# Moving the swap masks of a VectorE sorting network from PSUM to SBUF

### What is the reference?

```python
for i in range(weight.shape[0]):                       # five rounds
    m = h @ weight[i]
    msgs = m[src] * edge_attr[:, None]
    agg = jax.ops.segment_sum(msgs, dst, num_segments=n_nodes)
    h = gru_cell(agg, h, w_ih, w_hh, b_ih, b_hh)
```

### What was edited?

In the second piece the mask of each step goes to the buffer `m.D[n % 4]` in SBUF instead of one of three PSUM banks, and the predicated copy reads it there. With four buffers the wait for an earlier swap reaches one step further back. The first piece is as before: its masks are made by ScalarE, in PSUM.

```diff
@@ def edges_order
     if m.second:
-        masks, _ = like(PS[:, 4 + n % NMASK, :], old)
-        if n >= NMASK:
-            v.wait_ge(*s["swapped"](n - NMASK + 1))
+        masks, _ = like(m.D[n % NK], old)
+        if n >= NK:
+            v.wait_ge(*s["swapped"](n - NK + 1))
         for (a, b), k in zip(old, masks):
             ins = v.tensor_tensor(k, a, b, ALU.is_gt)
         ins.then_inc(s["mask"].sem, 1)
@@ def edges_swap
     old, _ = halves(m.W[where][buf][0:P], C, kind, block)
     new, _ = halves(m.W[where][1 - buf][0:P], C, kind, block)
-    masks, mask = like(PS[:, 4 + n % NMASK, :].bitcast(I32), old)
+    masks, mask = like((m.D[n % NK] if m.second else PS[:, 4 + n % NMASK, :]).bitcast(I32), old)
     v.wait_ge(*s["mask"](n + 1))
     v.wait_ge(*s["copied"](n + 1))
```

### Where does the old version spend its time?

How to read it: one execution, slowest core, us unless ns; L and a number is a source line. 1 busy time by engine, 2 the same in 40 slices (tenths; PEclk the granted TensorE clock), 3 DMA queues, 4 the chain that set the end, 5 groups by cost and what they waited for, 6 DMA issues and landing times.

```text
span 5528.4 us, 62945 instructions
## 1 busy us (share of the span) xinstructions
PE 4163.2 (75%) x17066; PEld 2610.6 (47%) x17066; DVE 2731.5 (49%) x6537; ACT 1669.9 (30%) x3661; POOL 2304.9 (42%) x2646
## 2 busy tenths in 40 slices
PE   3111305577999999999999779487777776998798
PEld 2010102234545555555445338276666664776564
DVE  7898102223464345353222322665555557888535
ACT  5333100000010000000000321476666665887221
POOL 3677777772000000000000101677777775887124
PEclk8555657788999999999999889799888987999797
DMA  9910304565421322322322324577787774888423
GB/s 360 376 35 1 133 27 144 174 221 169 147 95 70 132 95 70 132 95 72 127 95 85 117 91 134 165 240 237 233 244 237 241 239 139 273 272 268 159 65 118
DMA packets 383965, 874.47 MB, mean 158 GB/s; under 512 B 87682, under 2 KB 187917, under 8 KB 356370
## 3 DMA queue, kind: packets, MB, share of 16 engines
q1 hardware_dynamic: 253154, 695.43, 35.7%
q0 software_dynamic: 76816, 147.75, 10.3%
q10 hardware_dynamic: 53664, 27.26, 1.7%
HBM read 582.98 MB, written 287.26 MB: 157 GB/s over the span
## 4 chain that ended last, share of the span: by engine, by line
PE 50%; POOL 26%; issue 10%; DVE 8%; DMA 5%; ACT 1%; DVEq 0%; POOLq 0%; SPq 0%; ACTq 0%
PE PS L1145 20%; POOL adjacency_more L619 10%; POOL mem L2067 10%; POOL adjacency L619 5%; PE PS L2545 5%; PE PS L1171 3%; PE PS L1173 3%; DMA mem<-gat_rows,mem 2%; PE PS L2978 2%; PE PS L1715 2%; PE PS L2998 2%; PE PS L1553 2%; PE PS L1179 2%; PE PS L1176 2%; PE PS L2110 1%
## 5 line engine op out<-in xcount | busy, mean ns | idle before, releaser
L1145 PE MATMUL PS<-mem 128*128 128x512 f32 (+1 forms) x3500 | 1392.0, 558 | 404.5 <-DVE mem L1284 400.6
L1145 PEld LDWEIGHTS PS<-mem 128*128 128x128 f32 x3500 | 636.2, 196 | 1123.5 <-issue 777.2
L2067 POOL DMA_INDIRECT mem<-gat_rows,mem x832 | 818.2, 983 | 260.9 <-issue 238.5
L1330 POOL TENSOR_TENSOR mem<-mem 128x256 f32<-128x256 f32 x25 | 20.2, 842 | 1758.7 <-DMA mem<-x 1758.5
L619 POOL DMA_INDIRECT adjacency_more<-mem x526 | 555.5, 1056 | 174.0 <-issue 174.0
L1215 ACT ACTIVATE mem<-PS 128x512 f32<-128x512 f32 (+1 forms) x35 | 19.1, 545 | 1673.7 <-PE PS L1145 1673.7
L2110 PE MATMUL PS<-mem 128*128 128x256 bf16 x2496 | 384.0, 294 | 122.7 <-issue 110.8
L2148 ACT ACTIVATE mem<-PS,mem 128x256 f32<-128x256 f32 x832 | 424.7, 561 | 29.5 <-DVE mem L2175 15.7
L2545 PE MATMUL PS<-mem 128*128 128x264 f32 x1660 | 387.2, 390 | 29.0 <-DVE mem L2575 25.3
L265 PE MATMUL PS<-mem 106*128 106x106 f32 (+4 forms) x446 | 90.8, 352 | 391.9 <-DVE mem L431 269.8
L2102 PE MATMUL PS<-mem 128*128 128x128 f32 x1664 | 275.4, 292 | 127.1 <-DMA mem<-gat_rows,mem 126.2
(11 more groups left out here) (437 smaller groups left out, 6945.2 us busy)
## 6 DMA issues: line engine op xcount, KB each, us to landing
mem<-adjacency SPq DMA_DIRECT2D x150, 1280.0 KB, 5.4
gathered_rows<-mem SPq DMA_DIRECT2D x416, 264.0 KB
mem<-gathered_rows SPq DMA_DIRECT2D x208, 528.0 KB, 4.7
adjacency<-mem SPq DMA_DIRECT2D x56, 800.0 KB, 19.3
adjacency_more<-mem SPq DMA_DIRECT2D x56, 800.0 KB, 20.6
mem<-adjacency_more SPq DMA_DIRECT2D x30, 1280.0 KB, 13.5
adjacency<-mem SPq DMA_DIRECT2D x30, 1280.0 KB, 11.4
mem<-edge_slots ACTq DMA_DIRECT2D x26, 1024.0 KB
```

The lines of the kernel that those rows point to most:

```text
L1145: ins = t.matmul(PS[:, f, 0:n], lhsT=h[:, b, f * 128:(f + 1) * 128], rhs=m.pan[i % NPAN][:, j, 0:n], start=(b == 0), stop=(b == NB - 1))
L2067: g.indirect_dma_start(m.Dg[i % RING][:, k, j, :], None, HD[:, :], bass.IndirectOffsetOnAxis(ap=L.idxD[:, c:c + 1], axis=0)).then_inc(s[f" ...
```

### How long did it take before?

| what | value |
|---|---|
| median of 3 runs | 5529.73 us (5527.22 to 5535.55) |
| the profiled execution | 5529.73 us, span 5528.4 us |
| busy over the span | PE 75%, DVE (VectorE) 49%, POOL (GpSimd) 42%, ACT (ScalarE) 30% |
| first-piece scatters, line 619 | 256, from 178.7 to 559.2 us; 957 ns shortest, 1116 ns median |
| second-piece scatters, line 619 | 526, from 560.5 to 1288.7 us; 957 ns shortest, 962 ns median |
| idle time of POOL between two scatters | 0.30 us |
| 180 to 240 us | DVE busy 59.84 us, 34 scatters |
| 240 to 300 us | DVE busy 52.87 us, 42 scatters |
| 360 to 420 us | DVE busy 56.04 us, 42 scatters |

### What was expected?

It took GpSimd's first-piece scatters, not VectorE's sort, to bound the kernel. Some 25 to 30 scatters made later at 1.26 us each add about 35 us, all on the path: 5564 us, range 5526 to 5650.

### Faster or slower?

Slower: a run takes 1.0% more time than it did.

The changed kernel takes 5584.69 us (median of 4 runs, 5548.74 to 5592.78) against 5531.41 us before: ratio 1.0105, 95% interval 1.0078 to 1.0134. It is some 53 us slower. The profiled execution of it took 5588.75 us, span 5587.4 us, 59.0 us above the span before. All 24 executions of it on record lie between 5548.74 and 5613.68 us, with a median of 5589.5 us; the four runs of the comparison are among them.

A forecast was written before the change was run, and what follows sets the result against it.

The forecast's parts named there:

- The path: Second piece's sort: the chain runs through GpSimd's 256 first-piece scatters, not the sort; the last is issued at 559.2 us.
- VectorE's own savings: Second piece's sort: about 150 compares, writing SBUF instead of PSUM at nine ns less each, save 1.4 us, hidden.
- The other side: Predicated copy leaves GpSimd alone and takes some 50 ns less; sort ends 5 to 8 us sooner, time 5525 us.
- free window: Predicated copy, 868 ns per step: with two SBUF inputs it no longer lets a scatter run in its free 0.96 us.
- The prediction's sum: First-piece scatters during the second sort: some 25 to 30 made later at 1.26 us each, about 35 us on the path.
- the first 28 steps as unaffected: Start of the second piece's sort: already one scatter per step, the 1.66 us scatters, so nothing is lost there.
- one scatter per step of 1.95 us: Wide layout, 98 steps (191 us): scatters slow from one per 1.48 us to one per step, 98 instead of 129.
- The case that no scatter ever gets in between back-to-back instructions: Second piece's sort: scatters can't slip between back-to-back compares, some 100 are pushed back, time near 5650 us.

### Why was the prediction right in direction and low in size?

The forecast was 5564 us; the changed kernel took 5584.69 us, against 5531.41 us before. The scatters of each kernel, counted from the timelines by the layout that VectorE was working in (the mean us of one in brackets), are what the steps are judged by. Besides the profiled execution of 5588.75 us there is a second trace of the changed kernel, of an execution of 5565.78 us; it differs in a lower bound on two waited-for values only. The first 28 steps of the second piece's sort run in the wide layout without a turn.

| stretch | before | after the change, first trace | after the change, second trace |
|---|---|---|---|
| first 28 steps, 180 to 236 us | 32 (1.46) | 13 (4.14) | 37 (1.22) |
| wide layout (106 x 640), 236 to 521 us | 111 (1.18) | 99 (1.38) | 95 (1.46) |
| transposed layout (128 x 530), 236 to 521 us | 85 (1.08) | 69 (1.39) | 65 (1.47) |
| all up to 521 us | 229 | 184 | 199 |
| span of the kernel | 5528.4 us | 5587.4 us | 5564.4 us |

(The row "all" also has the one to three scatters from before 180 us.)

**The main cause.** With the mask in SBUF the predicated copy has two SBUF inputs, like the three instructions around it, and the scatters that GpSimd issues meanwhile lose the one long instruction of a step during which nothing held them up. They lie on the path that sets the end. With only that read moved to SBUF the kernel took 5568.28 us against 5527.49 us before, ratio 1.0094 (1.0068 to 1.0120), and with only the compare's write moved there it took 5529.86 us, ratio 1.0008 (0.9998 to 1.0017). Both of these leave out the swap of the weights: the mask that they read is always zero.

**The path.** The prediction said that the first piece's scatters, not VectorE's sort, hold the end, and that delay on them passes on whole. Right: their busy time grew by 61.4 us and the span by 59.0 us; in the second trace by 40.0 and 36.0 us. And with a VectorE copy of two elements added to each step of the changed kernel, the sort ended 10.7 us later, while the kernel took 5570.27 us, not more than the 5584.69 us without it.

**VectorE's own savings.** The prediction gave 1.4 us, hidden. Right: the compare went from 496 to 485 ns, the predicated copy from 868 to 873 ns. The other side that the prediction named, a predicated copy 50 ns faster that leaves GpSimd alone, met neither half.

**The mechanism.** The prediction said that the copy would stop being a free window. Right: a scatter that starts some 0.4 us into a predicated copy of 106x640 took 0.96 us before (17 of 17) and takes 1.25 to 1.27 us after (12 of 12); with only the read moved it takes 1.25 or 1.26 us (17 of 17), with only the write moved 0.95 to 0.97 us (20 of 20). The Trainium skill, "SBUF — State Buffer", section "Who interferes with whom", says that a VectorE instruction with two SBUF inputs contends with a GpSimd instruction that reads SBUF; this case agrees, by the 1.25 us against 0.96. The same section reports that `tensor_tensor` didn't stall DMA issue in its probe; here it does: a scatter that began in a compare with two SBUF inputs took 1.18 us instead of 0.96 already in the kernel before. The measurement decides. The compare in which that scatter began (at 325.77 us) is this row of the kernel before:

```profile
325.63 0.49 DVE L440 TENSOR_TENSOR PS<-mem 106x320 f32<-106x320 f32 x1
```

**The size: the terms that failed.** The prediction's sum was 25 to 30 scatters fewer during the sort, at 1.26 us each, 35 us, all of them in the wide layout. The profiled execution lost 45, and 45 times 1.26 is 57 us of the 59. The 25 to 30 don't follow from the prediction's own rates: it counted all 98 wide steps, and then said that the first 28 lose nothing. The other 70, at one scatter per 1.95 us instead of per 1.48 us, lose 22, which is 28 us. And three terms were sized wrongly:

- It took the first 28 steps as unaffected, since they ran at one scatter per step before. In the first trace they lost 19 of 32: single scatters took 6.13, 8.21, 9.58 and 17.43 us (a jam). In the second they lost none (37 against 32). Of the two traces' difference this is the largest part, 24 scatters fewer in the first trace, of which its later stretches gave 8 back; that it also makes the spread of the executions without a trace, 5548.74 to 5613.68 us, is likely and not shown. When the filling of the second matrix with zeros, which runs at that time, was put off until after these steps, a scatter of 19.80 us came all the same, so these transfers are not its cause.
- It left the transposed layout out. That lost 16 and 20 of 85. There too the predicated copy had been the free window: all 17 scatters that started in one took 0.96 us before, and after the change the 22 that did took 1.01 to 3.17 us, none of them its free time. The copies of line 433, with one SBUF input and mostly small, stand in this layout before and after and don't replace it.
- In the later wide steps it expected one scatter per step of 1.95 us. They came every 1.38 + 0.30 = 1.68 us (first trace), since a scatter can still slip in where one VectorE instruction follows another; they lost 12 and 16. This error went the other way and hid part of the first two. The trace of the kernel before already had it: between 180 and 521 us, 41 of its delayed scatters ended 0.90 to 0.94 us after one instruction with two SBUF inputs had followed another (line 431 behind 430, or 440 behind 431), the same time as others behind the start of a predicated copy.

Without a jam, in the second trace, the loss was 30 scatters and 36 us. That this equals the prediction's 35 us is luck, since it is made up of other parts. The typical execution, near 5585 to 5590 us, is above that. The case that no scatter ever gets in between back-to-back instructions, 100 of them pushed back, didn't come.

**What stays open.** Why a scatter slips in at some boundaries between two instructions with two SBUF inputs and not at others, and so what starts a jam, isn't settled. With the read alone moved the kernel took 40.8 us more than the kernel before on the same chip; with the whole change, on another chip, 61.1 us more than the kernel before there. The intervals of the two ratios, 1.0068 to 1.0120 and 1.0094 to 1.0130, overlap, so whether the write adds something on top of the read was not shown either way.

### What carries over to other kernels?

Before an operand moves from PSUM to SBUF to save a bank or a few nanoseconds, ask which VectorE instructions then have two SBUF inputs, and whether GpSimd is issuing indirect DMAs meanwhile: if those are on the path, the free stretches between such instructions are worth more than VectorE's own time. In the profile, compare the duration of a GpSimd issue that starts inside each kind of VectorE instruction; a shortest and a median that differ, and a maximum of several VectorE instructions, are the sign. When a stretch without any free instruction is unavoidable, a short one per step gives a waiting scatter a place to get in. Here a copy of two elements per step left no scatter over 2.01 us in the first 28 steps, in one trace; but scatters then came at about one per step there, and the kernel, at 5570.27 us, stayed well above the 5527.49 us of the kernel before. Only a long free instruction kept the rate.

### What did the runs show of the hardware?

- A GpSimd indirect DMA, 0.96 us to issue when nothing disturbs it, was held for 17.43 us (and 19.80 us with the DMA engines 5% busy) by back-to-back VectorE instructions of 0.5 to 0.9 us, each with two SBUF inputs. The one of 17.43 us wasn't let in at the first boundary between two of them, nor at some thirty that followed (eight and a half steps of four or five instructions).
- VectorE hardly pays: its predicated copy took 873 ns with the mask in SBUF and GpSimd waiting behind it, against 868 with the mask in PSUM.
- A VectorE copy of 2 elements within SBUF, 0.16 us, is enough to let a waiting scatter in; in the rows at 326.52 and 328.55 us of the kernel that had one per step, the scatter ended 0.92 us after that copy started.
- Where the output of a compare lies, in PSUM or in SBUF, made no difference to the scatters: 1179 ns each in both cases.
- Whether a jam comes differs between executions of one kernel: of two traces of the changed kernel one had it and one not. The changed kernel's times spread over 36 us in six runs, those of the kernel before over 9 us in eleven on the same chip.
